# Zero fill of the expert rows: runs of 16 or 8 neighbouring blocks per expert in place of one block of each expert

## What was changed

One transfer of the fill still copies 64 partitions of 16 KB, 1 MB in all, and the number of transfers under each semaphore and the rows they cover stay the same. Only which blocks of 16 KB one transfer writes is different. Before, transfer `j` writes block `j` of each of the 64 experts. Now a transfer of the first half writes 16 neighbouring blocks of 4 experts, and one of the later quarters writes 8 neighbouring blocks of 8 experts. `D` is 256, `CAP` 512 and `n` 16, so an expert has 32 blocks.

```diff
             n = H1 * SEQ // D
-            pieces = y_rows.rearrange("(e j n) d -> j e (n d)", j=ROW_FILLS, n=n)
-            for j in range(ROW_FILLS):
-                zeros = D1[E * (j % 2):E * (j % 2 + 1)].rearrange("p a b -> p (a b)")
-                done = ("low_rows_cleared", "low_rows_cleared", "third_rows_cleared",
-                        "last_rows_cleared")[4 * j // ROW_FILLS]
-                sp.dma_start(pieces[j], zeros).then_inc(S[done], 16)
+            per_expert = CAP // n
+            blocks = y_rows.rearrange("(e a n) d -> e a (n d)", a=per_expert, n=n)
+            j = 0
+            for lo, hi, done in ((0, per_expert // 2, "low_rows_cleared"),
+                                 (per_expert // 2, 3 * per_expert // 4, "third_rows_cleared"),
+                                 (3 * per_expert // 4, per_expert, "last_rows_cleared")):
+                experts = E // (hi - lo)
+                for i in range(hi - lo):
+                    zeros = D1[E * (j % 2):E * (j % 2 + 1)].rearrange("p a b -> p (a b)")
+                    sp.dma_start(blocks[i * experts:(i + 1) * experts, lo:hi], zeros).then_inc(S[done], 16)
+                    j += 1
```

## The program it belongs to

```python
xbuf = jnp.zeros((E, C, D)).at[e_sorted, pos].set(x[tok_sorted], mode='drop')   # E=64, C=512, D=256
g = jnp.einsum('ecd,efd->ecf', xbuf, w_gate)
u = jnp.einsum('ecd,efd->ecf', xbuf, w_up)
y = jnp.einsum('ecf,edf->ecd', jax.nn.silu(g) * u, w_down)
y_pair = y[e_sorted, safe_pos] * (s_sorted * valid)[:, None]
out = jnp.zeros((N, D)).at[tok_sorted].add(y_pair)
```

## Where the time went without the edit

| | us |
|---|---|
| time, median of 3 runs | 1406.25 |
| the profiled execution's own time | 1401.52 |
| its span | 1399.7 |
| TensorE matmul busy | 1295.9 (93%) |
| VectorE busy | 999.6 (71%) |
| ScalarE busy | 798.8 (57%) |
| GpSimd busy | 452.8 (32%) |

### Its profile

How to read it: one execution, slowest core, us unless ns; L and a number is a source line. 1 busy time by engine, 2 the same in 40 slices (tenths; PEclk the granted TensorE clock), 3 DMA queues, 4 the chain that set the end, 5 groups by cost and what they waited for, 6 DMA issues and landing times.

```text
span 1399.7 us, 28606 instructions
## 1 busy us (share of the span) xinstructions
PE 1295.9 (93%) x9260; PEld 1155.8 (83%) x9260; DVE 999.6 (71%) x2071; ACT 798.8 (57%) x1543; POOL 452.8 (32%) x490
## 2 busy tenths in 40 slices
PE   5898873999999999599999999999999999999998
PEld 4566643788888888489899899999998998998997
DVE  5698864677777777667677677676686776776655
ACT  4222313566666666366666666666666666666663
POOL 1066777411011102435233252262162253341110
PEclk9999986999999999899999999999999999999999
DMA  9993234898998898511010010010010010000000
GB/s 311 425 373 130 98 112 144 276 302 299 297 305 295 294 311 298 198 31 31 16 35 20 16 46 9 15 52 0 22 45 2 28 37 15 26 26 1 9 1 9
DMA packets 58383, 173.67 MB, mean 124 GB/s; under 512 B 10064, under 2 KB 26960, under 8 KB 56144
## 3 DMA queue, kind: packets, MB, share of 16 engines
q1 hardware_dynamic: 35952, 103.61, 20.8%
q0 software_dynamic: 21504, 67.13, 15.3%
q10 hardware_dynamic: 864, 2.12, 0.4%
HBM read 86.83 MB, written 85.98 MB: 123 GB/s over the span
## 4 chain that ended last, share of the span: by engine, by line
PE 62%; DMA 11%; issue 8%; DVE 6%; POOL 6%; ACT 4%; SPq 2%; another core or an unknown queue 0%; DVEq 0%; POOLq 0%; ACTq 0%
PE bank L857 18%; DMA experts<-in_moe_in 10%; PE bank L862 9%; PE bank L909 7%; PE bank L846 6%; POOL y_rows L436 5%; PE bank L892 4%; PE bank L882 4%; PE bank L950 3%; PE bank L893 2%; PE bank L883 2%; PE bank L775 1%; DVE experts L1582 1%; DVE experts L1569 1%; ACT experts_r L1034 1%
## 5 line engine op out<-in xcount | busy, mean ns | idle before, releaser
L857 PE MATMUL bank<-layer_r 128*128 128x256 f32 x2048 | 308.3, 288 | 9.4 <-issue 4.9
L1373 DVE TENSOR_TENSOR layer_r<-W,layer_r 128x1024 fp32r<-128x1024 f32 (+2 forms) x229 | 256.4, 1120 | 47.8 <-ACT layer_r L1192 47.8
L857 PEld LDWEIGHTS bank<-layer_r 128*128 128x128 f32 x2048 | 266.2, 191 | 14.1 <-issue 12.8
L1192 ACT ACTIVATE layer_r<-W 128x1024 fp32r<-128x1024 f32 (+2 forms) x226 | 221.6, 981 | 58.5 <-PE bank L909 37.4
L587 POOL TENSOR_TENSOR layer<-layer 128x256 f32<-128x256 f32 x120 | 87.3, 727 | 423.1 <-ACT layer L1267 422.6
L775 PE MATMUL bank<-experts_r 128*96 128x512 f32 x768 | 193.7, 401 | 4.2 <-DVE experts_r L1557 3.9
L550 POOL DMA_INDIRECT rows<-y_rows,sidx x128 | 169.5, 1324 | 50.4 <-issue 29.2
L862 PE MATMUL bank<-layer_r 128*128 128x256 f32 x1024 | 175.4, 283 | 0.0
L775 PEld LDWEIGHTS bank<-experts_r 128*96 128x96 f32 x768 | 121.1, 163 | 51.9 <-issue 6.7
L436 POOL DMA_INDIRECT y_rows<-W x128 | 129.7, 1013 | 61.9 <-issue 56.0
L862 PEld LDWEIGHTS bank<-layer_r 128*128 128x128 f32 x1024 | 145.6, 192 | 0.0
(11 more groups left out here) (143 smaller groups left out, 2283.0 us busy)
## 6 DMA issues: line engine op xcount, KB each, us to landing
y_rows<-D SPq DMA_DIRECT2D x32, 1024.0 KB, 38.5
experts<-y_rows POOLq DMA_DIRECT2D x64, 512.0 KB, 4.6
y_rows<-experts SPq DMA_DIRECT2D x64, 512.0 KB, 4.5
W<-in_w SPq DMA_DIRECT2D x32, 416.0 KB, 5.2
experts<-in_moe_in SPq DMA_DIRECT2D x64, 192.0 KB, 5.0
experts<-in_moe_down SPq DMA_DIRECT2D x64, 96.0 KB, 4.6
y_rows<-W POOLq DMA_INDIRECT x128, 2.5
rows<-y_rows,sidx POOLq DMA_INDIRECT x128, 3.0
```

The lines of the kernel that those rows point to most:

```text
L857: pe.matmul(out, Whi1[s][:, c * step + at:c * step + at + P], x_[:, c, :], start=(n == 0 and c == 0 and x_ is hi), stop=False, skip_group_ ...
L1192: nc.scalar.activation(Whi1[i % 2][:, 0:W.shape[1]], W, ACT.Copy).then_inc(S["d_whi"], 1)
L1373: return nc.vector.tensor_tensor(dst, src, hi.bitcast(F32), ALU.subtract)
```

## Timing with the edit

Slower: a run takes 12.1% more time than it did.

The changed kernel takes 1574.94 us, the median of 4 runs (1574.23 to 1579.25), where the kernel before took 1405.76 us beside it (4 runs, 1403.36 to 1409.4). The ratio is 1.1213, with a 95% interval of 1.119 to 1.1237: 169 us slower.

What follows compares the result with a forecast made beforehand. The transfer engines were taken to bind during the zero fill, which GpSimd's scatter awaits. Start at 5 us, 235 us of bytes and about 15 us besides put its end near 255 us; 1406 + 140 is 1546 us, range 1480 to 1585.

Steps and rivals of the forecast that it cites:

- A transfer is dealt to the engines by its outermost count: Zero fill: destination counts of 4, later 8, would put 4, later 8, of the 16 transfer engines to work; called likeliest.
- The bytes at full rate: 157 + 39 + 39 = 235 us on the lowest engines: Zero fill: first 16 MB on 4 engines, two later 8 MB on 8, at 26.8 GB/s per engine, 235 us.
- About 15 us for the input loads and scatters on the same engines: During the fill: other work on the transfer engines, added to a start at 5 us and the fill's bytes.
- 255 us: End of the fill's last quarter, which GpSimd's turn 3 scatter awaits: forecast near 255 us instead of by 112.87 us.
- The first 16 MB clear near 170 us: First half of the fill: done near 170 us, where GpSimd's first scatter ran at 74.68 us before.
- The turns behind the last wait move as a whole, and nothing gives it back: After GpSimd's last wait for the fill: all later work shifts by some 140 us; experts and second layer unchanged.
- The forecast of 140 us: Whole kernel: the shift of everything behind the last wait, added to 1406 us to give 1546 us.
- The way to the other side: 64 pieces on all 16 engines, and neighbouring blocks a little faster, 1401 us: Rival for the fill: at most the 5.59 us wait goes, giving 1401 us; chance of a faster kernel 0.06.

## Review

### Why the prediction was right in its mechanism and 29 us short

The main cause of the 169 us: the zero fill runs on 4 and then 8 of the 16 transfer engines, because the outermost count of its destinations fell from 64 to 4 and 8, and GpSimd's scatter waits for the fill. With the same 16 neighbouring blocks in each transfer of the first half, but an outermost count of 16 throughout, the kernel took 1405.45 us (ratio 0.9987 to before). With the blocks of before (one of each expert in a transfer) and outermost counts of 4 and 8 it took 1579.58 us (1.1218).

Point by point:

- **A transfer is dealt to the engines by its outermost count.** This was the forecast's likeliest case, and no row before showed it. It held: the busy share from 40 to 60 us was 0.25 at 107 GB/s, where it had been 1.01 at 426 GB/s; with a count of 8 throughout it was 0.51 at 215 GB/s. The packets of the queue fit in all runs: 35952 with 16 engines, 35632 with 4 and 8, 35696 with 8 throughout, 35824 with 8 for the later half alone, 35760 with 4 for the first half alone.
- **The bytes at full rate: 157 + 39 + 39 = 235 us on the lowest engines.** The figure of 26.8 GB/s per engine held while only the four-engine transfers ran (107 / (0.25 x 16)). It did not hold where both kinds were in flight: 22.0 GB/s from 150 to 190 us. With only the first half changed, 16 busy engines moved 243 GB/s, 15.3 each. With the same transfers, but those of the first half reading only partitions 0 to 63 and the rest only 64 to 127, the four-engine ones kept 26.8 GB/s on each engine (16 KB in 611 ns), and GpSimd's first wait for the fill ended 22 us earlier (178.06 us against 200.41). So they are slowed when the other kind reads the same half of the partitions. The sum took the full rate throughout; that was one of the two missed sizes.
- **About 15 us for the input loads and scatters on the same engines.** This was the other missed size. The kernel before has the figure in its own trace: its fill began at 5 us, its 33.55 MB at 426 GB/s take 79 us, and the last of it landed near 112.87 us, so some 29 us went to other work, slower stretches and engines that finished after the others. The same account of the changed kernel is 281.6 - 5 - 235 = 42 us. The miss of the wait's end, 281.6 against 255 us, would then be 14 us from the 29 that I put at 15, and 13 us from the lower rate. That split is an estimate by subtraction.
- **The first 16 MB clear near 170 us.** The first scatter ran at 191.19 us, 21 us later. In the run with the sources apart it ran at 178.06 us, so some 13 of the 21 us go with the shared half (an estimate, since the later transfers there were on 16 engines and not on 8) and 8 us with the other work.
- **The turns behind the last wait move as a whole, and nothing gives it back.** It held. The wait ended 168.75 us later, the first weights of the experts were issued 169.4 us later, the first expert's result was stored 169.4 us later, and the time grew by 169.2 us. The forecast of 140 us is smaller because the wait's end was forecast too early.
- **The way to the other side: 64 pieces on all 16 engines, and neighbouring blocks a little faster, 1401 us.** Neither part held. The kernel that brought the 16 engines back and kept neighbouring blocks ran at 426 GB/s from 40 to 60 us, the rate of before, and took 1405.45 us.

The time of 1574.94 us lies inside the range of 1480 to 1585 us, near its upper end. Reading each kind from its own half of the partitions freed the four-engine transfers, but it didn't raise the total (251 GB/s against 243 from 150 to 180 us), since the 16-engine transfers, now all reading one half, are slow by themselves: 220 GB/s with all 16 busy. Which partitions of a half meet stays open. That the shared source is the cause in the changed kernel too, with 8 engines in place of 16 for the later transfers, is inferred and not shown.

### What to carry to other kernels

Look at the outermost count of both sides of a transfer, not only at its bytes and the length of its runs. Here 1 MB in 64 pieces of 16 KB ran on 16 engines or on 4, depending only on whether the destination was written as `[64, ...]`, `[16, 4, ...]` or `[4, 16, ...]`. If neighbouring blocks are wanted, put the dimension with the count of 16 outermost, by permuting the two. When a queue copies from 64 partitions at a time, let neighbouring transfers read different halves, as this kernel does: that ran at 426 GB/s, and always the same half at 220.

The profile tells within one row: here a busy share of 0.25 or 0.51 during the bulk copy was a transfer on 4 or 8 engines.

A fill that looks nearly hidden (5.59 us of waiting in the kernel before) is not cheap to slow down. It had no slack, and what its end moved by appeared in the time: with the whole change, with a count of 8 throughout, and with either half alone, the wait's end moved by 168.8, 81.5, 55.6 and 140.4 us, and the span of the same execution grew by 172.5, 82.6, 59.1 and 146.1 us.

### What the runs showed of the hardware that I had not expected

- Transfers of unlike width that were in flight together and read the same two halves of the partitions in turn were slow per engine: 26.8 GB/s for the four-engine ones by themselves, 22.0 with eight-engine ones behind them, 15.3 with 16-engine ones behind them (share 0.99, 243 GB/s). When the four-engine ones read one half and the 16-engine ones the other, the four-engine ones kept 26.8 (16 KB in 611 ns).
- 16 engines that all read from the same 64 partitions moved 220 GB/s; those that read both halves in turn moved 426.
- Blocks of 16 KB written 512 KB apart and blocks written next to each other ran at the same 426 GB/s.
